# First projection of a two-layer decoder: norm factors spread once for queries and once for keys

### Which function is being tuned?

```python
q = jax.nn.silu(x @ Wq.T)            # x is the layer norm of the input
k = jax.nn.silu(x @ Wk.T)
v = jax.nn.silu(x @ Wv.T)
...                                  # 16 heads of 16 features
r_q = jnp.linalg.norm(q, axis=-1, keepdims=True)
r_k = jnp.linalg.norm(k, axis=-1, keepdims=True)
q_dir = q / (r_q + EPS)
k_dir = k / (r_k + EPS)
scores = jnp.einsum('bhnd,bhmd->bhnm', q_dir, k_dir)
scores = scores * (r_q * sq) * (jnp.swapaxes(r_k, -2, -1) * sk)
```

### What does the change do?

Both tiles of queries have the same factors in the same rows, and so have both tiles of keys. The change spreads each set once, queries into bank 6 and keys into bank 7, and both scalings of a set read that bank. The spread for queries stands after the first product of keys, that for keys after the second. The value products, which reuse banks 6 and 7, wait for two scalings (bank 6) and for all four (bank 7); before, for three and for four. The sums of squares are issued as queries, keys, queries, keys.

```diff
-            def spread_factors(j, it, par):
+            def spread_factors(s, it, par):
                 pe.wait_ge(s_fac[par], it + 1)
-                if j < 2:
-                    pe.wait_ge(s_vev[par], it * 4 + 4)
-                else:
-                    pe.wait_ge(s_sc[par], it * 4 + j - 1)
-                nc.tensor.matmul(ps[6 + j % 2][:, :], spreadT[0:NORMS, QK4[j][0], :], factor[:, :], start=True, stop=True).then_inc(s_bc[par], 1)
+                pe.wait_ge(s_vev[par], it * 4 + 2 * s + 2)
+                nc.tensor.matmul(ps[6 + s][:, :], spreadT[0:NORMS, s, :], factor[:, :], start=True, stop=True).then_inc(s_bc[par], 1)
...
                         products(2 + m, it, par)
                         if not first:
-                            spread_factors(2 * m, *prior(it, par))
-                            spread_factors(2 * m + 1, *prior(it, par))
+                            spread_factors(m, *prior(it, par))
...
-                        pe.wait_ge(s_sc[ppar], pit * 4 + 3 + i // 2)
+                        pe.wait_ge(s_sc[ppar], pit * 4 + 2 + i)
...
-                    for j, (s, m) in enumerate(QK4):
+                    for j, (s, m) in ((0, QK4[0]), (2, QK4[2]), (1, QK4[1]), (3, QK4[3])):
                         last = nc.tensor.matmul(ps[0][32 * s:32 * s + 32, :], head_of[:, :], square[j][:, :], start=(m == 0), stop=(m == 1))
...
-                for j in range(4):
-                    spread_factors(j, B // 2 - 1, 1)
+                for s in range(2):
+                    spread_factors(s, B // 2 - 1, 1)
...
-                dve.wait_ge(*before(s_bc, it, par, 4))
+                dve.wait_ge(*before(s_bc, it, par, 2))
...
             def scale(j, it, par):
-                dve.wait_ge(s_bc[par], it * 4 + j + 1)
-                nc.vector.tensor_tensor(qk[par][j][:, :], qk[par][j][:, :], ps[6 + j % 2][:, :], ALU.mult).then_inc(s_sc[par], 1)
+                dve.wait_ge(s_bc[par], it * 2 + j // 2 + 1)
+                nc.vector.tensor_tensor(qk[par][j][:, :], qk[par][j][:, :], ps[6 + j // 2][:, :], ALU.mult).then_inc(s_sc[par], 1)
```

### Where does the old version spend its time?

One profiled execution on the slowest core, in us unless ns is written; L12 is line 12 of the kernel. 1 busy time (PEld: TensorE's weight loads), 2 busy tenths in 40 slices (PEclk: granted clock), 3 DMA queues, 4 the chain that ended last, 5 costly groups with the idle time before them and its releaser, 6 DMA issues. The chain is left out here.

```text
span 2627.4 us, 40832 instructions
## 1 busy us (share of the span) xinstructions
PE 2293.3 (87%) x12468; PEld 1206.4 (46%) x12469; DVE 1512.0 (58%) x4167; ACT 1283.5 (49%) x1986; POOL 749.7 (29%) x902
## 2 busy tenths in 40 slices
PE   7978989978799999999709999598996989999975
PEld 3433444455423333334609999365664632222233
DVE  6765767627467777773510000345554568888856
ACT  4745655525536666664103333122322647777755
POOL 5540212214532322322040000264443441222220
PEclk9978999989889999999859999798997979999987
DMA  4746566434954544533645555210001784665332
GB/s 132 194 144 130 132 164 135 116 108 164 314 107 106 122 121 117 131 92 115 221 166 178 180 180 180 87 47 2 1 1 38 233 261 92 137 148 125 102 115 72
DMA packets 219006, 342.10 MB, mean 130 GB/s; under 512 B 42052, under 2 KB 141892, under 8 KB 209476
## 3 DMA queue, kind: packets, MB, share of 16 engines
q1 hardware_dynamic: 186804, 272.61, 38.6%
q10 hardware_dynamic: 28944, 58.86, 6.7%
q0 software_dynamic: 3072, 8.39, 1.0%
HBM read 226.02 MB, written 111.80 MB: 129 GB/s over the span
## 5 line engine op out<-in xcount | busy, mean ns | idle before, releaser
L1176 ACT ACTIVATE core_probs<-core_t 128x1024 f32<-128x1024 f32 (+3 forms) x768 | 684.8, 916 | 417.7 <-PE core_t L1097 186.0
L1055 PE MATMUL core_s<-core_ks,core_qs 96*128 96x512 bf16 (+3 forms) x1536 | 511.8, 373 | 47.0 <-DVE core_rowmax L1241 34.0
L1094 PE MATMUL core_t<-core_qs,core_ks 99*128 99x512 bf16 (+3 forms) x1536 | 484.8, 361 | 23.6 <-DMA core_qs<-core_maxrow 22.6
L1241 DVE CUSTOM_DVE_ANT_0 core_scratch<-core_s,core_add_q 128x512 f32<-128x512 f32 x512 | 341.9, 690 | 147.4 <-PE core_s L1055 136.5
L1081 PE MATMUL core_o<-core_probs,core_vs 128*32 128x512 f32 (+3 forms) x3072 | 371.9, 556 | 1.0 <-ACT core_probs L1176 0.9
L1055 PEld LDWEIGHTS core_s<-core_ks,core_qs 96*128 96x128 bf16 x1536 | 147.1, 99 | 476.8 <-DVE core_rowmax L1241 236.1
L1244 DVE TENSOR_REDUCE core_rowmax<-core_s 128x1 f32<-128x512 f32 x512 | 324.9, 682 | 54.7 <-PE core_s L1055 54.4
L1241 DVE CUSTOM_DVE_ANT_0 core_scratch<-core_s,core_ahead_q 128x128 f32<-128x128 f32 (+3 forms) x512 | 235.7, 487 | 109.3 <-PE core_s L1055 101.4
L965 POOL CAST core_maxpart<-core_rowmax 128x16 bf16<-128x16 f32 x96 | 19.0, 198 | 824.1 <-issue 800.8
L1094 PEld LDWEIGHTS core_t<-core_qs,core_ks 99*128 99x128 bf16 x1536 | 147.8, 99 | 152.3 <-DMA core_qs<-core_maxrow 26.8
L1798 DVE TENSOR_TENSOR moe_y<-moe_bank,moe_b 128x256 f32<-128x256 f32 x39 | 16.5, 424 | 323.2 <-PE moe_bank L1739 323.2
(11 more groups left out here) (232 smaller groups left out, 3201.1 us busy)
## 6 DMA issues: line engine op xcount, KB each, us to landing
moe_w1t<-in_moe_w ACTq DMA_DIRECT2D x39, 1024.0 KB, 5.0
qk_split<-proj_parts SPq DMA_DIRECT2D x96, 384.0 KB, 4.7
v_heads<-proj_v SPq DMA_DIRECT2D x24, 1024.0 KB, 7.9
core_vs<-v_heads SPq DMA_DIRECT2D x24, 1024.0 KB, 10.6
core_over<-attn_recips SPq DMA_DIRECT2D x96, 256.0 KB
attn_turned<-core_turned SPq DMA_DIRECT2D x96, 256.0 KB, 7.5
core_qs<-qk_split SPq DMA_DIRECT2D x48, 384.0 KB, 5.4
core_ks<-qk_split SPq DMA_DIRECT2D x48, 384.0 KB, 8.1
```

Of the source, the lines that this page charges most:

```text
L1055: nc.tensor.matmul(s_bank[slot_of(u) % RING_BANKS][:, 0:n], qs[par][0:SROWS, h, i * P:(i + 1) * P], ks[par][0:SROWS, h, 0:n], start=True, ...
L1094: last = nc.tensor.matmul(out, ks[par][0:MROWS, h, kt * P:(kt + 1) * P], qs[par][0:MROWS, h, c0:N], start=True, stop=not masked)
L1176: nc.scalar.activation(probs[s % 2][:, 2 * pair:2 * pair + 2, c0:N], t_bank[pair][:, :, c0:N], ACT.Exp, scale=scale).then_inc(s_exp[pair], 1)
L1241: nc.vector.tensor_tensor_reduce(out=scratch[slot_of(u) % RING_BANKS][:, 0:n], in0=bank[:, 0:n], in1=add, scale=1.0, scalar=-3.0e38, op0=A ...
```

### How long did it take before?

| what | value |
|---|---|
| median of 3 runs | 2627.8 us |
| profiled execution | 2629.13 us, span 2627.4 us |
| TensorE (PE) busy | 2293.3 us, 87% of the span |
| VectorE (DVE) busy | 1512.0 us, 58% |
| ScalarE (ACT) busy | 1283.5 us, 49% |
| GpSimd (POOL) busy | 749.7 us, 29% |
| first projection | from the start to about 181 us |
| spread products (L399), passes | 64, of 589 ns median |
| TensorE busy from 96 to 114 us | 17.56 of 18.00 us, clock 1.00 |

### What did the forecast say?

The prediction took the path from first spread over third scaling and ScalarE's value copies to the next factors as the bound, not TensorE; 6 us over seven periods plus 1.7 us at the end, less 1 us for clock: 2621 us, range 2614 to 2628.

### Did it help?

Run time stayed within half a per cent, down by 0.43%.

The changed kernel takes 2617.55 us (median of 17 runs, 2609.76 to 2629.28); the kernel before, timed beside it, takes 2629.94 us (17 runs, 2618.47 to 2641.63). The ratio is 0.9957, with a 95% interval of 0.9944 to 0.997. By this ratio the gain is 11.3 us of 2629.94, with an interval of 7.9 to 14.7 us (the two medians alone differ by 12.4 us). The time lies inside the range that was stated. The kernel is faster by more than 0.3%, which had been given a chance of 0.42, less than the 0.54 for a change within 0.3%; the forecast gain of 6.8 us was too small.

The account below looks back on a forecast made before the run.

Parts of the forecast that it names:

- the clock: TensorE in the batches: some 1.5 us idle per period makes some dip to half rate, mostly on value products; 1 us off.
- The main cause: First projection's batches: the spread removed ahead of the key product shortens each period; seven periods give 7 x 0.85 = 6 us.
- an earlier third scaling: VectorE in each batch: the third scaling comes 0.9 us sooner, just inside the 0.97 us VectorE waited.
- Which path closes the pace: Each batch: first spread, key product, second spreads, third scaling, splits, value copies, root, reciprocal, next factors; TensorE not setting the pace.
- the predicted chain: Part of that path: remaining scalings and splits, ScalarE's value copies, root and reciprocal lead to the next factors.
- The other half becomes TensorE idle time: TensorE in each batch: of 1.8 us saved by both pairs, the half not ahead of the key product becomes idle.
- The end: Projection's end: four spreads stand bare, 7.19 us at the low clock; two fewer are worth some 1.7 us.
- The order of the sums of squares: Sums of squares in each batch: order moves nothing, as ScalarE is busy with value copies and a table load.

### Why was the prediction right, and where its path was not?

The prediction was 2621 us, a gain of 6.8 us, from a sum of 7.7 us less 1 us for the clock. Measured were 2617.55 us and a gain of 11.3 us (7.9 to 14.7). Point by point:

- **The main cause.** TensorE's own run of products sets the pace, that is, the time from one batch's first spread to the next batch's. Each surplus spread product fills 0.85 us of that run. With both gone TensorE comes from the first spread to the next query products in 10.39 us instead of 11.23: 1.7 us less work, of which 0.88 us go into a new wait. So the middle batches follow each other at 17.12 us instead of 17.97, and the end of the projection is 1.56 us shorter. With the merged spreads alone, and the old order of the sums, the ratio was 0.996, about that of the whole change (0.9957). Forecast were 7 x 0.85 = 6 us, measured 6.2 us over the seven paces, against a trace of the four spreads whose last batch ran at full rate. This agreement is in part luck: the forecast took 0.85 us for an earlier third scaling, and the 0.85 us that came are what two products leave when that wait is paid.

- **Which path closes the pace: wrong.** The prediction took it to run from the second pair of spreads over the third scaling, the splits, ScalarE's value copies, the root and the reciprocal to the factors. It said that TensorE does not set the pace, and that only the product ahead of the second key product counts. With an unused product put back exactly there, VectorE's wait of 0.97 us before the third scaling was back and the pace was still only 17.42 us, not 17.97: the other product, put at nothing, had cost 0.55 us a batch. What closed the pace stands in this stretch of the timeline before the change:

```profile
103.63 3.72 PE L455 MATMUL proj_bank<-proj_wv,proj_xnT 128*128 128x256 f32 x16
...
107.28 1.92 PE L465 MATMUL proj_bank<-proj_square,proj_head_of 128*32 128x512 f32 x8
...
109.13 3.70 PE L388 MATMUL proj_bank<-proj_xnT,proj_wqe 128*128 128x512 f32 x8
...
111.08 3.35 DVE L581 RECIPROCAL proj_ratio<-proj_ratio 64x512 f32<-64x512 f32 x1
...
113.23 2.04 POOL L353 TENSOR_TENSOR proj_square<-proj_qk 128x512 f32<-128x512 f32 x2 [2.09 <-ACT proj_qk L491]
...
114.46 1.35 DVE L585 SCALAR_TENSOR_TENSOR proj_factor<-proj_ratio,proj_small,proj_root 64x512 f32<-64x512 f32 x1
...
115.74 2.09 DVE L221 TENSOR_SCALAR proj_xn<-x_res,proj_ln_mean_var,proj_ln_rstd 128x256 f32<-128x256 f32 x4
```

  TensorE runs without a gap from the first spread (97.90) to the query products (109.13), 11.23 us. Their output lets ScalarE make the queries, and GpSimd squares them until 113.23 + 2.04 = 115.27. VectorE's factor instruction starts when the reciprocal is done, but ends only at 114.46 + 1.35 = 115.81, that is 0.54 us after the squares. After the change the squares end at 93.66 and the factors at 94.20, and with the product put back ahead at 112.01 and 112.55: 0.54 us each time. Where an added wait kept the squares away from it, in the kernel before, the instruction took 0.74 us. So VectorE's factors waited for GpSimd's squares, though no semaphore says so, and those waited for TensorE. By way of the reciprocal the factors could have been ready at 114.46 + 0.74 = 115.20, so the predicted chain had 0.61 us to spare.

  From the query products to the next spread it is 6.73 to 6.74 us before and after the change and with either product put back. The rest of the pace is TensorE's way from the spread to the query products: 11.23 us before, 10.69 us with the product ahead (the value products then take 4.04 us instead of 3.72, as they wait some 0.3 us for the fourth scaling), 10.39 us with an unused product behind the second spread instead, and 10.39 us with none. When, in the kernel before, GpSimd had to hold its squares back until the factors were made, the first part fell to 6.23 us, but TensorE's part rose to 11.86 us and the ratio was 1.0.

  The Trainium skill, "SBUF — State Buffer", section "SBUF: two separate sides", has a rule for this: an instruction of VectorE with two inputs in SBUF and one of GpSimd that reads SBUF share a port pair as an exclusive lock, held for the whole instruction. The trace agrees: the factor instruction, which reads two tiles, ended 0.54 us after the last square in these three kernels.

- **"The other half becomes TensorE idle time": right in effect, for another reason.** Without either surplus product TensorE would reach the query products after 11.23 - 1.7 = 9.5 us. But it now waits 0.61 us for the fourth scaling before it may write bank 7. Counted from start to start, the value products fill 102.80 - 98.27 = 4.53 us instead of 107.28 - 103.63 = 3.65 before, so the wait costs 0.88 us, which gives about the 10.39 us measured. The fourth scaling is late since VectorE's rest instruction ahead of it (it makes what is left of a tile for the three-part split, and reads two tiles as well) meets a square: it takes 1.24 us instead of 0.68 and ends at 98.98 + 1.24 = 100.22, again 0.54 us after the square (98.64 + 1.04 = 99.68). With one product put back behind the second spread the wait was gone and the pace was the same, 17.12 us; that the two limits lie so close together is a coincidence of this kernel's sizes.

- **The end: right.** For two products fewer at the end of the projection, where TensorE runs at half rate and nothing hides it, 1.7 us were forecast; the trace gave 1.56 us, and two unused products put back there cost 1.3 us.

- **The order of the sums of squares: right.** It was forecast to move nothing. Alone it gave a ratio of 0.9996 (0.9978 to 1.0014), and the group took 1.91 us against 1.92 before.

- **The clock: wrong.** A loss of 1 us was taken off for stretches at half rate, since 1.32 us of idle time stood ahead of a half-rate stretch before. The idle time of a pace came in two pieces instead of one of 1.5 us, 0.44 and 0.61 us, and the clock stayed full, as this row of the kernel after shows (columns: stretch, its length, TensorE's busy time and passes, granted clock, DMA share, GB/s):

```profile
58.00:145.00 87.00, 81.05 (x256) 1.00 0.70 206
```

  In the last batch the same idle 1.32 us stood ahead of products at full rate. The half-rate stretch of the profile before, 1.7 us, is not fixed to this place: with only the order of the sums changed it was missing too.

- **What stays open.** The projection and its end account for 7.8 us, just below the interval of 7.9 to 14.7 us; the two other kernels with this pace in the middle batches gained 10.5 us (the old order of the sums) and 8.4 us (a product put back behind) by their ratios. The 3.5 us between 7.8 and 11.3 are not explained. Single profiles can't settle it: from the first vector score of the first core to the first context transpose of the second projection, code that is the same in all, it took 421.6 us before, 417.5 us after, and between 420.8 and 429.5 us in the six other kernels. The clock is a rival for part of it. Among 35 runs of the kernel before, one run with a mean granted clock 0.001 higher than another was some 1.8 us faster (a straight line through them). The mean of the 17 runs after is 0.9256 and that of these 35 is 0.9246, which would be about 1.8 us as an estimate. That difference is hardly above its scatter, and nothing here shows whether the change caused it.

### What carries over to other kernels?

Look for the path that closes a loop by time as well as by semaphores: where an instruction lasts much longer than its shortest instance (here 1.35 against 0.74 us), ask what ran beside it and count that as its releaser. An idle gap of 0.44 us on a nearly full engine does not clear the engine, as the gap's releaser can itself wait for it over two others. Take out work of a loop piece by piece in thought: here two products of 0.85 us each gave 0.85 us together, as the wait for a bank stood right behind them. Work moved away from one collision can meet the next: squares held back freed the factors and stretched the layer norm.

### What did the runs show of the hardware that was not expected?

- VectorE's factor instruction (64 x 512, two tiles read) took 0.74 us alone, and 0.81, 1.09 and 1.35 us when GpSimd's square ran into it; its end was fixed by the square's end plus 0.54 us. Kept apart by a wait it took 0.74 us, and the layer norm's four instructions, which read one tile each, took 3.61 us beside three squares and 2.09 us beside one.
- The idle time of 1.32 us ahead of the last batch's spread was followed by a half-rate stretch in one trace (four passes in 3.68 us) and not in those of the changed kernel and of the order alone (1.98 us).
- TensorE's first query products took 6.63 us in the profile before and 5.44 us in that after for the same eight passes, which alone made 1.2 us of the difference between these two profiles.
